# Query and key stacks loaded as contiguous runs, and the second head group's stack loaded block by block

## The edit

The three parts lie next to each other in HBM for each block and group, in rising order for keys and falling order of slots for queries, so that a stack is loaded in pieces of 3, 2 and 1 parts (48, 32 and 16 rows): 6 loads in place of 12, with the same bytes. The stack of group 1 is loaded in three steps: blocks 0 and 1 behind the row of maxima of block 0, block 2 behind that of block 1, and block 3 behind that of block 2. The loads of the mixture's weights move from behind the third row to behind the sixth. ScalarE's scaling of the query weights moves behind the first part of the first layer normalization.

```diff
-Q_PARTS = (0, 0, 0, 1, 1, 2)
-K_PARTS = (0, 1, 2, 0, 1, 0)
+STACK_PARTS = ((0, 0, 3), (3, 1, 3), (5, 2, 3)), ((0, 0, 3), (3, 0, 2), (5, 0, 1))
+PART_SLOTS = (2, 1, 0), (0, 1, 2)
...
-STACK_DMAS = 12
+STACK_DMAS = 6
...
-        q_parts = nc.dram_tensor("q_parts", [3, NG, NB, HD, G, TB], BF16, kind="Internal").ap()
-        k_parts = nc.dram_tensor("k_parts", [3, NG, NB, HD, G, TB], BF16, kind="Internal").ap()
+        q_parts = nc.dram_tensor("q_parts", [NB, NG, 3, HD, G, TB], BF16, kind="Internal").ap()
+        k_parts = nc.dram_tensor("k_parts", [NB, NG, 3, HD, G, TB], BF16, kind="Internal").ap()
...
-                    sp.dma_start(parts[:, 2 * m + g, b, :, :, :].rearrange("r d h t -> (d h) r t"),
+                    sp.dma_start(parts[b, 2 * m + g, :, :, :, :].rearrange("r d h t -> (d h) r t"),
                                  qk_p[64 * g:64 * g + 64, n, :, :]).then_inc(pj_out[l][n], 16)
 
             def load_parts(group, b0, b1, signal):
 
-                for n in range(6):
-                    at = slice(HD * n, HD * n + HD)
-                    for stack, parts, r in ((q_stack, q_parts, Q_PARTS[n]), (k_stack, k_parts, K_PARTS[n])):
-                        sp.dma_start(stack[at, group % 2, b0:b1, :, :].rearrange("d b h t -> d b (h t)"),
-                                     parts[r, group, b0:b1].rearrange("b d h t -> d b (h t)")).then_inc(signal, 16)
+                for stack, parts, pieces in ((q_stack, q_parts, STACK_PARTS[0]), (k_stack, k_parts, STACK_PARTS[1])):
+                    for n, r0, r1 in pieces:
+                        at = slice(HD * n, HD * (n + r1 - r0))
+                        sp.dma_start(stack[at, group % 2, b0:b1, :, :].rearrange("r b h t -> r b (h t)"),
+                                     parts[b0:b1, group, r0:r1].rearrange("b r d h t -> (r d) b (h t)")).then_inc(signal, 16)
...
-                load_stack(l, 1)
+                if l == 1:
+                    load_places(1)
                 for what, n in SIDE_ORDER:
...
                         blk = n // NA * NB + A_STEPS[n % NA][1]
-                        if blk == 2:
-                            sp.wait_ge(a_split[l], 3)
+                        if blk < NB - 1:
+                            sp.wait_ge(a_row[l][blk % 2], 48 * (blk // 2 + 1))
+                            for b in ((0, 1), (2,), (3,))[blk]:
+                                load_parts(1, b, b + 1, at_stack[l][1])
+                        elif blk == NB + 1:
+                            sp.wait_ge(a_split[l], blk + 1)
                             if l == 1:
                                 sp.wait_ge(down_mm[0], NT // 2)
                             load_mix(l)
...
-                    pool.tensor_tensor(qk_p[:, n, 2, :], qk_r[:, n % 2, :], qk_p[:, n, 1, :], ALU.subtract).then_inc(pj_parts[l], 1)
+                    pool.tensor_tensor(qk_p[:, n, PART_SLOTS[n % 2][2], :], qk_r[:, n % 2, :], qk_p[:, n, 1, :], ALU.subtract).then_inc(pj_parts[l], 1)
...
-                act.activation(qk_p[:, n, 0, :], psum[:, PJ_BANKS[n], :], ACT.Identity, bias=bcol[:, l, which, m:m + 1]).then_inc(pj_top[l], 1)
+                act.activation(qk_p[:, n, PART_SLOTS[which][0], :], psum[:, PJ_BANKS[n], :], ACT.Identity, bias=bcol[:, l, which, m:m + 1]).then_inc(pj_top[l], 1)
...
                 if l == 0:
+                    ln_block(0, 0)
                     quarter(0)
-                    ln_block(0, 0)
                     ln_evac(0, 0)
...
-                    pe.wait_ge(at_stack[l][par], STACK_DMAS * 16 * ((grp + 1) // 2))
+                    pe.wait_ge(at_stack[l][par], STACK_DMAS * 16 * (0, NB, 1, NB + 1)[grp])
...
```

More of the change, by code:

```diff
@@ L1067, in project @@
                             dve.wait_ge(pj_parts[l], count - 1)
-                        V.scalar_tensor_tensor(qk_r[:, n % 2, :], bank, bcol[:, l, which, m:m + 1], qk_p[:, n, 0, :],
+                        V.scalar_tensor_tensor(qk_r[:, n % 2, :], bank, bcol[:, l, which, m:m + 1], qk_p[:, n, PART_SLOTS[which][0], :],
                                                ALU.add, ALU.subtract).then_inc(pj_free[l], 1)
```

## What the kernel has to compute

```python
x = x + attention0(layernorm(x))          # 2048 x 256
x = x + mixture0(layernorm(x))
x = x + attention1(layernorm(x))
x = x + mixture1(layernorm(x))

def attention(x):                          # per head, 16 heads of 16
    q, k, v = x @ Wq + bq, x @ Wk + bk, x @ Wv + bv
    s = q @ k.T * 0.25                     # second layer: - slope * |t - s|
    s = where(causal, s, -inf)
    return softmax(s) @ v                  # then @ Wo + bo
```

## Where the time went without the edit

| | |
|---|---|
| median of 3 runs | 1459.59 us (1454.97 to 1463.5) |
| profiled execution's own time | 1459.7 us |
| its span in the profile | 1457.8 us |
| TensorE matmul, busy | 1363.5 us (94%) |
| VectorE busy | 967.9 us (66%) |
| ScalarE busy | 685.1 us (47%) |
| stack loads of one group, page's DMA list | 256.0 KB each, 12 of queries and keys, 16.0 and 18.0 us to landing (median) |
| row of maxima, page's DMA list | 4.0 KB each, 96 of them, 1.6 us to landing (median) |

### Its profile

One profiled execution on the slowest core, in us unless ns is written; L12 is line 12 of the kernel. 1 busy time (PEld: TensorE's weight loads), 2 busy tenths in 40 slices (PEclk: granted clock), 3 DMA queues, 4 the chain that ended last, 5 costly groups with the idle time before them and its releaser, 6 DMA issues.

```text
span 1457.8 us, 20051 instructions
## 1 busy us (share of the span) xinstructions
PE 1363.5 (94%) x7816; PEld 615.4 (42%) x7816; DVE 967.9 (66%) x1985; ACT 685.1 (47%) x856; POOL 202.2 (14%) x345
## 2 busy tenths in 40 slices
PE   6869999999999998999997899999999999899998
PEld 3423334333333244656553333333333334375565
DVE  5668889888898515454358788988888861423321
ACT  3324465666666762223132355666666676313211
POOL 2311231211211100001032104112112110100000
PEclk9978999999999998999998899999999999899999
DMA  5582105205100000100147510450440000000000
GB/s 173 150 128 51 30 5 66 34 5 75 25 5 9 9 1 4 42 1 16 50 116 135 92 33 6 50 62 5 54 58 5 8 5 4 4 4 11 15 15 15
DMA packets 40345, 57.50 MB, mean 39 GB/s; under 512 B 12608, under 2 KB 31304, under 8 KB 40136
## 3 DMA queue, kind: packets, MB, share of 16 engines
q1 hardware_dynamic: 35642, 51.62, 19.8%
q0 software_dynamic: 4608, 4.60, 1.5%
HBM read 36.92 MB, written 14.68 MB: 35 GB/s over the span
## 4 chain that ended last, share of the span: by engine, by line
PE 83%; DVE 10%; DMA 3%; ACT 2%; issue 1%; POOL 1%; SPq 0%; DVEq 0%; ACTq 0%
PE psum L839 18%; PE psum L807 16%; PE psum L823 15%; PE psum L935 9%; PE psum L913 6%; DVE mx L1086 5%; PE psum L921 5%; PE psum L765 3%; PE psum L858 2%; DMA q_stack<-area 2%; PE psum L827 2%; PE psum L811 2%; PE psum L773 2%; PE psum L871 1%; PE psum L741 1%; DVE area L1103 1%
## 5 line engine op out<-in xcount | busy, mean ns | idle before, releaser
L1086 DVE TENSOR_REDUCE mx<-psum 128x1 f32<-128x512 f32 (+3 forms) x1120 | 679.8, 666 | 78.8 <-PE psum L811 40.5
L673 ACT ACTIVATE work<-psum 128x1024 f32<-128x1024 f32 (+3 forms) x640 | 541.8, 893 | 398.3 <-PE psum L823 259.5
L807 PE MATMUL psum<-k_stack,q_stack 108*128 108x512 bf16 (+7 forms) x1280 | 391.1, 361 | 13.3 <-DVE mx L1086 11.7
L823 PE MATMUL psum<-q_stack,k_stack 99*128 99x512 bf16 (+7 forms) x1280 | 348.7, 354 | 21.1 <-DMA q_stack<-area 19.5
L839 PE MATMUL psum<-work,v_all 128*17 128x512 f32 (+3 forms) x2560 | 297.2, 537 | 6.6 <-DVE area L1103 6.1
L807 PEld LDWEIGHTS psum<-k_stack,q_stack 96*128 96x128 bf16 (+1 forms) x1280 | 115.8, 99 | 295.9 <-DVE mx L1086 234.7
L823 PEld LDWEIGHTS psum<-q_stack,k_stack 99*128 99x128 bf16 (+1 forms) x1280 | 118.6, 99 | 166.8 <-ACT work L673 60.9
L935 PE MATMUL psum<-w_mix,work 128*128 128x256 f32 x512 | 125.8, 406 | 0.9 <-DVE work L1229 0.9
L1125 DVE TENSOR_TENSOR xs<-psum,xs 128x512 f32<-128x512 f32 x32 | 22.1, 691 | 136.6 <-PE psum L935 88.3
L935 PEld LDWEIGHTS psum<-w_mix,work 128*128 128x128 f32 x512 | 102.9, 204 | 22.0 <-issue 5.8
L811 PE MATMUL psum<-tri,ident_bf 128*128 128x128 bf16 x512 | 102.3, 226 | 0.0
(11 more groups left out here) (114 smaller groups left out, 867.4 us busy)
## 6 DMA issues: line engine op xcount, KB each, us to landing
q_stack<-q_parts SPq DMA_DIRECT2D x36, 256.0 KB, 16.0
k_stack<-k_parts SPq DMA_DIRECT2D x36, 256.0 KB, 18.0
q_parts<-work SPq DMA_DIRECT2D x32, 192.0 KB, 2.7
k_parts<-work SPq DMA_DIRECT2D x32, 192.0 KB, 2.7
xT<-area POOLq DMA_DIRECT2D x32, 128.0 KB, 2.5
q_stack<-q_parts SPq DMA_DIRECT2D x48, 64.0 KB, 2.8
k_stack<-k_parts SPq DMA_DIRECT2D x48, 64.0 KB, 2.8
xs<-x SPq DMA_DIRECT2D x4, 512.0 KB, 7.4
```

Source lines behind the costliest of these rows:

```text
L673: act.activation(probs[:, (2 * k + hh) % 4, :, 0:w], psum[:, 2 * hh:2 * hh + 2, 0:w], ACT.Exp).then_inc(at_exp[l], 1)
L807: last = pe.matmul(dst, q_stack[0:KA[l], par, i // TPB, h0 + h, i % TPB * P:(i % TPB + 1) * P], k_stack[0:KA[l], par, s0 // TB, h0 + h, s0 ...
L823: last = pe.matmul(psum[:, h, 0:w], k_stack[0:KB[l], grp % 2, j // TPB, h, j % TPB * P:(j % TPB + 1) * P], q_stack[0:KB[l], grp % 2, b, h, ...
L1086: V.tensor_reduce(mx[:, h0:h0 + nh, i, s0 // TB], slot[:, 0:nh * w].rearrange("p (h c) -> p h c", h=nh), AX.X, ALU.max).then_inc(a_max[l], 1)
```

## Forecast, written ahead of the run

TensorE, in fixed order and nearly always busy, was taken as the bound, so only its waits move the end. 18 us of waits, 2.7 us of issue and 0.3 us of scaling sum to 21 us: 1438.6 us; predicted 1438.5, range 1431 to 1448.

## Measured

Faster: a run takes 1.6% less time than it did.

| | before | after |
|---|---|---|
| median | 1460.45 us (4 runs, 1454.97 to 1463.5) | 1435.58 us (4 runs, 1435.16 to 1436.64) |
| ratio to before | | 0.9835, 95% interval 0.9805 to 0.9865 |
| profiled execution, its own time | 1459.7 us | 1435.49 us |
| span in the profile | 1457.8 us | 1433.7 us |
| TensorE matmul, busy | 1363.5 us (94%) | 1362.1 us (95%) |

What follows compares the result with a forecast made beforehand.

Steps and rivals of the forecast that it cites:

- 9 us per layer, 18 in all: Pass B of block 1, once per layer: the row of maxima lands near TensorE's request, taking 18 us off the chain.
- this wait lay on the path to the end: Attention, pass B of block 1: TensorE waits 9.8 us per layer for its row of maxima, and such waits move the end.
- The step that failed: Group 1's stack load: only 1.57 MB stays ahead of the row, whose lateness of 13.4 us then about goes, at 115 GB/s.
- 13.7 us of spared transfer against 13.4 us of lateness: Group 1's stack load: the half no longer ahead takes 13.7 us at 115 GB/s, about the row's lateness of 13.4 us.
- The first term: SyncE's issue in the first layer, ahead of the store the next projection needs: six issues for twelve save about 2.7 us.
- The second term: ScalarE's moved scaling of the query weights: it may give 0.3 us.
- the clock would give nothing: At the wait for the row: the clock is already at 0.50 before it, so no gain is counted.
- The strongest way to slower: Mixture weights beside group 1's second row hold it up about 15 us per layer, ending near 1468 us; slower overall: 0.02.

## Looking back

### Why the prediction was right in its sum, and where a step of it failed

The main cause of the gain is that pass B of block 1 no longer waits for its row of maxima, once in each layer: 19.5 us of TensorE's idle time before, none after. Seen in the trace, everything behind this place moved 10.1 us forward in the first layer and 9.9 us in the second. The forecast took 9 us per layer, 18 in all; the two steps measured 20.0 us. That this wait lay on the path to the end was right, and no other took its place. The whole change was forecast at 21 us and measured at 24.9 us by the medians, 24.1 us in the traces: 20.0 us at the two waits, 3.7 us at the start, 0.4 us between.

The step that failed is the reason given for it: that leaving half of the stack's bytes, 1.57 MB, ahead of the row would be enough at the old rate of 115 GB/s. With the staging alone, loads in the old shape, the kernel took 1447.8 us, 12.4 us less than before, where the forecast had 18 us for it. In its profiled execution, which with 1452.3 us was the longest of four, 11.2 us of the wait stayed. The forecast set 13.7 us of spared transfer against 13.4 us of lateness, as if the row stood behind every byte issued before it. It did not: before, it landed at 105.7 us while the DMA engines stayed 93 to 100% busy up to 112 us, so it had already overtaken part of the loads. With half of the bytes it landed about 2 us after the last load had ended, and sparing 13.4 us of transfer had brought it forward by 4.8 us in that execution. That the sum still came out near is in part luck: the forecast used the new shape of the loads for SyncE's issue only, and it was their faster transfer that took the rest of the wait. The Trainium skill, page DMA: Bandwidth & Descriptors, section Queues, rings and completion order, says that an engine takes its queues in turn and changes only between packets. A row sent from GpSimd's queue that landed at 105.7 us, ahead of loads issued before it from SyncE's, agrees with that; no run here shows the turns themselves, and with half of the bytes the row landed behind all the loads.

What stood in place of the missing microseconds is the transfer's speed. The old loads, 16 rows of two or four blocks each, moved at about 117 GB/s with the DMA engines full. Wide loads of four blocks, the whole stack at once, moved at 143 to 184 GB/s, left 12.1 us of wait, and the kernel took 1448.2 us. The same bytes, still all at once but one block per load, moved at 221 to 225 GB/s, left 3.4 us, and took 1438.6 us. So loading block by block was worth 9.6 us by that one edit, and the staging on top of it the last 3.0 us by the medians, to 1435.6 us. The width of the loads, 48 or 32 rows in place of 16, hardly counts for the wait once each holds one block: with 16-row loads of one block, staged, 0.8 us of wait was left and the kernel took 1438.0 us. The page DMA: Bandwidth & Descriptors of the Trainium skill, section Rules for kernel authors, advises to coalesce many small transfers into a large one, and counts transfers under 64 KB as mostly overhead. Here 24 loads of 64 to 192 KB beat six of 256 to 768 KB with the same bytes, so for this shape and size the measurement decides against coalescing. Why loads of several blocks are slower on a full set of DMA engines was not settled. The new order of the parts in HBM alone is not the reason: in the new order, 16-row loads of four blocks moved the third group's stack at 121 to 123 GB/s, against 113 to 115 in the old. A load of one block reads one unbroken stretch of HBM, and a load of several jumps between stretches; whether that is the reason was not tested.

The start was forecast at 2.7 us for the halved issues of SyncE and 0.3 us for the moved scaling; the projection of the first layer ended 3.7 us earlier. The first term was right: with 12 loads per block in place of 6, and the rest of the change kept, the second row of maxima came 2.5 us later. The time was 2.4 us longer by the medians, though the fastest execution with 12 loads, 1435.2 us, was as short as the change's. The second term was not worth its 0.3 us at the end: with the scaling put back, in one execution, the projection ended 0.8 us later, and some hundred microseconds on the two traces were level.

That the clock would give nothing was right: at the same place the granted clock is 0.50 (1.2 GHz) after as before, and the shift grew only from 13.5 us at the end of the wait to 13.8 us further on.

The strongest way to slower, the mixture's weights, now loaded later, holding up the second group's second row of maxima, did not come about. In the second layer those loads start at 879.0 us and the row's first transfer at 879.3 us; the row took 4.2 to 5.2 us to land, and TensorE did not wait. In the first layer it took 1.6 to 1.9 us.

### What to carry to other kernels

A small transfer that the critical path waits for is held up by whatever bulk load is in flight, so look at the rate and the share of the DMA engines at that place, not at the bytes alone: bytes ahead divided by the rate is no measure of the lateness once transfers overtake one another. Before splitting a bulk load in time, try its shape; here cutting the whole stack into loads of one run per partition raised its rate from between 143 and 184 GB/s to more than 220. And a load issued ahead of a store on the same queue costs its issue time to whoever waits for the store.

### What the hardware showed that was not expected

With the DMA engines 100% busy the same stack, in 4 KB runs, moved at about 117 GB/s in loads of 16 rows by two or four blocks, at about 163 GB/s in loads of 16 to 48 rows by four blocks, and at about 222 GB/s in loads of 16 to 48 rows by one block. The middle figure is seen undisturbed by the first group's rows at the load of the third group's stack, where the number of bytes and the place in the kernel are the same in both kernels. Before, and then after (windows):

```profile
242.00:246.00 4.00, 4.00 (x31) 1.65 (x28) 3.40 (x6) 2.46 (x4) 0.55 (x1) 1.00 1.05 115
246.00:250.00 4.00, 4.00 (x25) 1.30 (x24) 4.00 (x8) 2.74 (x4) 0.00 (x0) 1.00 1.04 113
```

```profile
228.00:232.00 4.00, 4.00 (x30) 1.59 (x27) 3.38 (x7) 2.46 (x4) 0.55 (x1) 1.00 1.04 169
232.00:236.00 4.00, 4.00 (x26) 1.36 (x23) 4.00 (x7) 2.74 (x4) 0.00 (x0) 1.00 1.06 163
```

The rate alone does not say how long a row takes. The row of maxima issued about 1 to 2 us behind the start of this load landed in 8.4 to 12.3 us before, and in 10.8 to 12.2 us after, though the loads around it moved at 163 to 169 GB/s in place of 113 to 115. TensorE waited for it in neither.

SyncE's issue was much the same, 0.41 to 0.49 us for each load, whether of 16 rows or of 48: three wide loads took 1.23 to 1.36 us, six narrow ones 2.62 to 2.95 us (the loads of the second group's first three blocks).
